# Decoder layer on one core: cross-attention weights scaled on GpSimd, first norms moved and shared, gate read by token

### What is the reference?

```python
x = _layernorm(x + _L0_xattn_ref(x, ctx_1024, ...), axis=-1)     # 16 heads of 16, 64 context rows
# cross-attention, for each batch and head:
att = jax.nn.softmax(jnp.einsum('bhtd,bhid->bhti', q, k) * (1.0 / np.sqrt(D)), axis=-1)
y = jnp.einsum('bhti,bhid->bhtd', att, v)
out = jnp.einsum('btc,oc->bto', y.transpose(0, 2, 1, 3).reshape(B, T, C), Wo) + bo
# then
x = x + _msa(_layernorm(x, ln1_w, ln1_b), w_qkv, w_proj)         # self-attention over 1024 tokens
x = x + _moe_mlp(_layernorm(x, ln2_w, ln2_b), gate_w, gate_b, w1, w2)
x = _layernorm(x)
```

### What does the change do?

In `cross_attention` the matmuls by ones go. VectorE sums the 64 exponentials of each head and takes 16 reciprocals, GpSimd scales the weights ahead of their transposes, and ScalarE copies the product into yT. Products and projection lag the scores by two slots; the projection takes a free half of bank 6. The norms of batch 0 start at slot 11 and are spread over single tiles. Behind the last slot the tiles of batch 0 are transposed and taken into xT, and VectorE makes the first norm of batch 1. In `project_and_attend` batch 0 therefore needs neither transposes nor copies, batch 1 no first norm, and of each second norm ScalarE makes four of eight tiles. The self-attention writes its results by token, so `gate` has no gather. Two of the eight loads of w2 move from `gate` to `route`, and some keep-awake matmuls are moved or cut. Three functions that nothing called are deleted.

```diff
+    shift = sb("shift", [P, TPB])
     U = 2 * KT
-    dve_steps, var_done, rstd_done, normed, xs_done, xT_done, xT_copied = (sem("c_" + n) for n in (
-        "dve_steps", "var_done", "rstd_done", "normed", "xs_done", "xT_done", "xT_copied"))
+    dve_steps, rstd_done, normed, xs_done, xT_done, xT_copied = (sem("c_" + n) for n in (
+        "dve_steps", "rstd_done", "normed", "xs_done", "xT_done", "xT_copied"))
     qk_done, high_done, rest_done, mid_done, low_done = (sem("c_" + n) for n in (
         "qk_done", "high_done", "rest_done", "mid_done", "low_done"))
     stored = [sem("c_stored0"), sem("c_stored1")]
     v_done, v_copied = sem("c_v_done"), sem("c_v_copied")
+    shift_done, xs_late = sem("c_shift_done"), sem("c_xs_late")
+    LATE = TPB // 2
...
             def scale(b, r):
-                pool.wait_ge(var_done, 2 * b + r + 1)
+                pool.wait_ge(dve_steps, 3 * (2 * b + r))
+                if r == 0:
+                    pool.wait_ge(xs_late, b)
                 pool.tensor_tensor(rstd[:, :], mv[:, :, 1], neg_half[:, :], ALU.pow).then_inc(rstd_done, 1)
 
             for b in range(B):
                 if b < B - 1:
-                    scale(b, 0)
+                    if b > 0:
+                        scale(b, 0)
                     scale(b, 1)
...
             def turn_tiles(b):
-                if b > 0:
-                    pe.wait_ge(xs_done, b)
+                pe.wait_ge(xs_done, b)
                 for n in range(TPB):
+                    if n == LATE:
+                        pe.wait_ge(xs_late, b)
...
-            turn_tiles(0)
...
+            def norm_late(b):
+                act.wait_ge(shift_done, b + 1)
+                need(act, xT_done, 2 * b)
+                for n in range(LATE, TPB):
+                    nm = act.activation(xs[:, n, :], X[:, (b + 1) * TPB + n, :], ACT.Identity, bias=shift[:, n:n + 1],
+                                        scale=rstd[:, n:n + 1])
+                nm.then_inc(xs_late, 1)
...
-            take_tiles(0, 0)
-            take_tiles(0, 1)
             for b in range(B):
                 for u in range(U):
                     if u >= 1:
                         middle(b, u - 1)
+                    if u == 2 and b < B - 1:
+                        norm_late(b)
                     high(b, u)
...
             def norm(b, r):
+
                 tiles = X[:, (b + 1) * TPB:(b + 2) * TPB, :]
-                dve.wait_ge(rstd_done, 2 * b + r + 1)
+                dve.wait_ge(rstd_done, 2 * b + r)
                 if r == 1:
-                    dve.wait_ge(xT_done, 2 * b + 2)
-                for n in range(TPB):
+                    dve.scalar_tensor_tensor(out=shift[:, :], in0=mv[:, :, 0], scalar=-1.0, in1=rstd[:, :],
+                                             op0=ALU.mult, op1=ALU.mult).then_inc(shift_done, 1)
+                    need(dve, xT_done, 2 * b)
+                for n in range(LATE if r == 1 else TPB):
                     tp = dve.tensor_scalar((tiles, xs)[r][:, n, :], tiles[:, n, :], mv[:, n, 0:1], rstd[:, n:n + 1],
                                            ALU.subtract, ALU.mult)
                 if r == 0:
                     tp.then_inc(normed, 1)
-                    dve.wait_ge(normed, b + 1)
+                    dve.wait_ge(normed, b)
                 else:
                     tp.then_inc(xs_done, 1)
...
             for b in range(B - 1):
-                first_half(b, 0)
-                second_half(b, 0)
-                norm(b, 0)
+                if b > 0:
+                    first_half(b, 0)
+                    second_half(b, 0)
+                    norm(b, 0)
+                remainder(b, 0)
                 first_half(b, 1)
-                remainder(b, 0)
                 second_half(b, 1)
                 remainder(b, 1)
                 norm(b, 1)
...
-                        y_all[:, ds(s - 3, 1), :, :].rearrange("p o (j r) d -> p (o j) r d", j=4), yt[:, :, :, 0:DK],
...
+    stats_n = sb("stats_n", [P, TPB, 6])
+    mv_n = sb("mv_n", [P, TPB, 2])
+    rstd_n = sb("rstd_n", [P, TPB])
...
-    SLOTS = NT + 3
-    CLOSES = 4
+    total_done, rec_done, weighed = (sem(n) for n in ("total_done", "rec_done", "weighed"))
+    probsT, probsT_copied, pv, yT_done, out_done, out_copied, res_done = (sem(n) for n in (
+        "probsT", "probsT_copied", "pv", "yT_done", "out_done", "out_copied", "res_done"))
+    SLOTS = NT + 2
+    CLOSE_FROM = 11
...
-            first = [("turn", m + 2)] if m + 2 < PAIRS else []
-            return first, [("query1", m + 1)] if m + 1 < PAIRS else []
-        return [], [("query0", m + 2)] if m + 2 < PAIRS else []
+            first = [("query1", m + 1)] if m + 1 < PAIRS else []
+            return first, [("turn", m + 2)] if m + 2 < PAIRS else []
+        return [("query0", m + 2)] if m + 2 < PAIRS else [], []
+
+    def close_stat_of(n):
+
+        return divmod(n - CLOSE_FROM, GT) if CLOSE_FROM <= n < CLOSE_FROM + 4 * GT else (None, 0)
...
+            def weigh(n):
+                pool.wait_ge(rec_done, n + 1)
+                alone(pool, spare)
+                pool.tensor_tensor(pr[:, n % 2, :, :], pr[:, n % 2, :, :],
+                                   rec[:, n % 2, :].unsqueeze(2).broadcast_to([P, H, C]), ALU.mult).then_inc(weighed, 1)
+
             power(0)
             power(1)
-            for m in range(2 * GT):
+            for m in range(GT):
+                add_bias(m)
+            power(2)
+            for m in range(GT, 2 * GT):
                 add_bias(m)
             for n in range(SLOTS):
                 g, r = n // GT, n % GT
-                if r == 0 and g + 2 < NG:
+                if r == 0 and 0 < g and g + 2 < NG:
                     power(g + 2)
+                if 0 <= n - 3:
+                    add_output(n - 3)
+                if 0 <= n - 1 < NT:
+                    weigh(n - 1)
                 if g + 2 < NG:
                     add_bias((g + 2) * GT + r)
-                if NT - TPB <= n < NT and n % 2 == 0:
-                    close_power(n % TPB // 2)
-                if 0 <= n - 3:
-                    add_output(n - 3)
+                c, k = close_stat_of(n - GT)
+                if c is not None and k == 0:
+                    close_power(c)
+            pool.wait_ge(close_var, 5)
+            pool.tensor_tensor(rstd_n[:, :], mv_n[:, :, 1], neg_half[:, :], ALU.pow).then_inc(close_rstd, 1)
+            add_output(NT - 1)
...
-                pe.wait_ge(probs, n + 1)
+                pe.wait_ge(weighed, n + 1)
...
             def products(n):
                 pe.wait_ge(probsT_copied, n + 1)
-                need(pe, yT_done, n)
-                for sums in range(2):
-                    for j in range(HP):
-                        jj = pair(j)
-                        at = 2 * DK * (jj % 4)
-                        mm = pe.matmul(ps[6][at:at + 2 * DK, sums * D + jj // 4 * P:sums * D + (jj // 4 + 1) * P],
-                                       (vblk[:, n // TPB, jj, :], ones_pair[:, :])[sums], prT[:, n % 2, j, :],
-                                       start=True, stop=True, skip_group_check=True)
+                need(pe, out_copied, n)
+                for j in range(HP):
+                    jj = pair(j)
+                    at = 2 * DK * (jj % 4)
+                    mm = pe.matmul(ps[6][at:at + 2 * DK, jj // 4 * P:(jj // 4 + 1) * P], vblk[:, n // TPB, jj, :],
+                                   prT[:, n % 2, j, :], start=True, stop=True, skip_group_check=True)
                 mm.then_inc(pv, 1)
 
-            def project(n, bank_used_by):
+            def project(n):
                 pe.wait_ge(yT_done, n + 1)
-                if bank_used_by:
-                    pe.wait_ge(piece_copied, NUMBER[bank_used_by[-1]] + 1)
-                need(pe, out_copied, n)
                 for k in range(KT):
-                    mm = pe.matmul(ps[7][:, 0:D], yT[:, n % 2, k, :], w_o[:, k, :], start=(k == 0), stop=(k == KT - 1))
+                    mm = pe.matmul(ps[6][:, D:2 * D], yT[:, n % 2, k, :], w_o[:, k, :], start=(k == 0), stop=(k == KT - 1))
                 mm.then_inc(out_done, 1)
 
-            stay_awake(pe, ident, ps[0], 24)
+            stay_awake(pe, ident, ps[0], 22)
             for p in EARLY:
                 if p == EARLY[4]:
                     pe.wait_ge(piece_copied, 1)
                 piece(p, ps[4 + NUMBER[p] % 4])
-            pe.wait_ge(ones_set, 3)
             for n in range(SLOTS):
                 if n < NT:
                     score(n)
-                turns, queries = pieces_of(n)
-                for p in turns:
-                    need(pe, out_copied, n - 2)
+                queries, turns = pieces_of(n)
+                for p in queries:
                     pe.wait_ge(piece_copied, NUMBER[p])
                     piece(p, ps[7])
+                if 0 <= n - 2:
+                    products(n - 2)
+                for p in turns:
+                    pe.wait_ge(piece_copied, NUMBER[p])
```

(198 more changed lines are left out.)

426 lines of the change are left out of this document (8 added, 418 removed).

### What does the profiler show before the change?

One profiled execution on the slowest core, in us unless ns is written; L12 is line 12 of the kernel. 1 busy time (PEld: TensorE's weight loads), 2 busy tenths in 40 slices (PEclk: granted clock), 3 DMA queues, 4 the chain that ended last, 5 costly groups with the idle time before them and its releaser, 6 DMA issues. The chain is left out here.

```text
span 1572.4 us, 45249 instructions
## 1 busy us (share of the span) xinstructions
PE 1501.7 (96%) x18762; PEld 1107.1 (70%) x18762; DVE 1134.4 (72%) x1703; ACT 879.7 (56%) x1608; POOL 379.6 (24%) x604
## 2 busy tenths in 40 slices
PE   7999999978899999999999999999998999999997
PEld 4656677655445666666666666666657889999997
DVE  5787798876868898988889898988855633333332
ACT  2223666654447888888888888888884311111111
POOL 4110332223431111111111111111111125454443
PEclk9999999998999999999999999999999989999999
DMA  6000000002341111111111111111105945656552
GB/s 203 1 21 11 11 2 2 2 1 78 107 159 42 43 35 43 36 41 38 39 39 38 41 36 43 35 42 37 39 13 157 284 161 204 201 194 212 186 214 67
DMA packets 80082, 124.12 MB, mean 79 GB/s; under 512 B 22243, under 2 KB 46949, under 8 KB 79878
## 3 DMA queue, kind: packets, MB, share of 16 engines
q1 hardware_dynamic: 74262, 105.87, 22.3%
q0 software_dynamic: 5616, 15.34, 2.6%
HBM read 94.66 MB, written 26.08 MB: 77 GB/s over the span
## 5 line engine op out<-in xcount | busy, mean ns | idle before, releaser
L548 DVE TENSOR_REDUCE sb_m_mx<-banks 128x1 f32<-128x1024 f32 x512 | 603.5, 1219 | 76.6 <-PE banks L307 68.7
L470 ACT ACTIVATE sb_m_pT<-banks 128x512 f32<-128x512 f32 x1024 | 556.4, 595 | 110.4 <-PE banks L336 99.4
L336 PE MATMUL banks<-sb_m_q,sb_m_k 99*32 99x512 bf16 x4096 | 467.2, 380 | 2.1 <-DMA sb_m_q<-sb_m_mx_parts 1.2
L307 PE MATMUL banks<-sb_m_k,sb_m_q 96*32 96x512 bf16 x4096 | 360.1, 379 | 0.8 <-DVE sb_m_mx L548 0.5
L351 PE MATMUL banks<-sb_m_pT,sb_m_v 128*32 128x256 f32 x4096 | 314.8, 378 | 0.7 <-ACT sb_m_pT L470 0.7
L336 PEld LDWEIGHTS banks<-sb_m_q,sb_m_k 99*32 99x32 bf16 x4096 | 178.0, 95 | 81.0 <-ACT sb_m_pT L470 6.1
L351 PEld LDWEIGHTS banks<-sb_m_pT,sb_m_v 128*32 128x32 f32 x4096 | 176.2, 109 | 59.8 <-ACT sb_m_pT L470 1.2
L307 PEld LDWEIGHTS banks<-sb_m_k,sb_m_q 96*32 96x32 bf16 x4096 | 158.5, 96 | 76.3 <-DVE sb_m_mx L548 5.6
L2484 ACT ACTIVATE sb_e_hT<-banks 128x512 f32<-128x512 f32 x78 | 46.6, 597 | 236.8 <-PE banks L2442 236.8
L228 POOL CAST sb_m_mx_parts<-sb_m_mxT 8x128 bf16<-8x128 f32 x64 | 18.1, 284 | 574.4 <-issue 563.5
L2442 PEld LDWEIGHTS banks<-sb_e_xT,w 128*128 128x128 f32 x1248 | 145.3, 192 | 3.4 <-DVE sb_e_xT L2494 1.5
(11 more groups left out here) (251 smaller groups left out, 1969.1 us busy)
## 6 DMA issues: line engine op xcount, KB each, us to landing
w<-in_w SPq DMA_DIRECT2D x47, 1024.0 KB, 5.2
sb_m_q<-q_parts SPq DMA_DIRECT2D x384, 32.0 KB, 1.8
sb_m_k<-k_parts SPq DMA_DIRECT2D x384, 32.0 KB, 1.8
q_parts<-sb_m_parts SPq DMA_DIRECT2D x24, 256.0 KB, 2.4
k_parts<-sb_m_parts SPq DMA_DIRECT2D x24, 256.0 KB, 2.4
X<-in_x SPq DMA_DIRECT2D x4, 1024.0 KB, 10.1
x_rows<-X SPq DMA_DIRECT2D x8, 512.0 KB, 8.3
z_rows<-sb_g_zs SPq DMA_DIRECT2D x8, 512.0 KB, 4.4
```

Source lines behind the costliest of these rows:

```text
L307: mm = pe.matmul(ps[2 * (k % 2) + h][c:c + 32, :], q_s[0:R, i, k * P + c:k * P + c + 32], k_s[0:R, i, h * 512:(h + 1) * 512], start=True, ...
L336: mm = pe.matmul(ps[rotating(use)][c:c + 32, :], k_s[:, i2, m * P + c:m * P + c + 32], q_s[:, i2, h * 512:(h + 1) * 512], start=True, stop ...
L470: act.activation(pT[:, m, h * 512:(h + 1) * 512], ps[rotating(f"b{m}{h}")][:, :], ACT.Exp).then_inc(exped, 1)
L548: dve.tensor_reduce(mx[:, par % 2, k:k + 1], pz[:, 2 * (k % 2):2 * (k % 2) + 2, :].rearrange("p q n -> p (q n)"), AX.X, ALU.max).then_inc( ...
```

### How long did it take before?

| | us |
|---|---|
| median of 3 runs | 1571.79 (1570.14 to 1575.17) |
| the profiled execution's own time | 1574.36 |
| its span in the profile | 1572.4 |
| TensorE busy (matmul) | 1501.7, 96% |
| VectorE busy | 1134.4, 72% |
| ScalarE busy | 879.7, 56% |
| GpSimd busy | 379.6, 24% |
| cross-attention, first output copy to last | 182.1 to 359.1 |
| self-attention, exponentials (1024 of 595 ns) | 556.4 |

### What happened to the run time?

The kernel now needs 1.0% less time.

| | before | after |
|---|---|---|
| median | 1571.0 us (1570.14 to 1575.17, 4 runs) | 1555.01 us (1552.98 to 1556.3, 4 runs) |
| ratio to before | | 0.990, 95% interval 0.9881 to 0.9918 |
| span in the profile | 1572.4 | 1552.5 |
| 24 intervals between the 32 subtractions, slots 0 to 24 | 131.1 | 126.9 |
| the last seven intervals | 44.2 | 35.6 |

The kernel is 16 us faster. The profiled executions differ by 19.9 us, of which 1.9 lie ahead of the changed code (the last addition of the autocorrelation ends 1.9 us earlier); the timed medians are the measure, the traces tell where. The "high part" is the first of the three bf16 parts of a unit of q or k (128x1024), taken by ScalarE.

The account below looks back on a forecast made before the run. A ring of subtract, exponential, sum and maximum was thought to limit a cross-attention slot. Slots less a longer drain 12 us, projection about 12, gate and route 3: 27 us less, 1545 us, range 1528 to 1563.

Parts of the forecast that it names:

- The sum: Whole kernel: 27 us less, from cross-attention with its drain, the projection, and gate and route.
- the forecast of 14 us ahead of the drain: Cross-attention's slots: the savings per slot before the 2 us for a longer drain, which leaves 12 us.
- 0.25 us off each of 24 slots: Cross-attention's first 24 slots: each 0.25 us shorter under the new ring.
- 1 us off each of the last eight: End of cross-attention, where batch 0's norms are added and VectorE is fuller: each slot 1 us shorter.
- VectorE's ring: New cross-attention slot: subtract, exponential, sum, maximum limit it; 4.9 us with the small reciprocal, 5.3 with hand-overs.
- The drain: End of cross-attention, after the last slot: 2 us longer.
- GpSimd's scaling: Cross-attention slot: GpSimd scales the weights in 2.14 us, judged by its 128x1024 subtraction, and this fits in the slot.
- the opposite case: Cross-attention: TensorE waits in order for GpSimd's scaling, slots grow to 6.6 us, time 1587; slower had chance 0.1.
- The projection: Projection of three batches, 86 us: some 20 us of work removed, but TensorE leaves room for only about 12.
- The 3 us for gate and route: Gate and route: 3 us less from the gather at the start and the moved loads.

### Why was the prediction right, and where it failed?

**The sum was forecast at 27 us, the kernel won 16.** The range, 1528 to 1563 us, held the time. The direction came from cross-attention, and there the forecast of 14 us ahead of the drain (0.25 us off each of 24 slots, 1 us off each of the last eight) was close: between the subtractions of its 32 tiles the trace has 4.2 us less in the first 24 intervals and 8.7 in the last seven. With the new cross-attention slots alone, the old projection and the old gate, the kernel took 1554.0 us against 1555.0 for the whole change. The slots are the outcome. That their size came out right is in part luck: the prediction knew how long the new slot would be, but not what had made the old one long, and it did not price the spreading of the norms, which shortened the last seven.

**The main cause is the 16 matmuls by ones of each slot, gone from TensorE.** The prediction named both what VectorE loses, a 1.75 us reciprocal, and what TensorE loses, and then reasoned from VectorE's ring alone. The runs tell the two apart. With those matmuls left out after the first slot and nothing else changed the kernel before was 10.2 us faster, and with as many put back the new kernel was 10.9 us slower. With the reciprocal cut from 1.75 to 0.26 us and TensorE's work unchanged the kernel before was 3 us faster, none of it in the first 24 intervals. In the middle the matmuls by ones explain the whole gain: intervals 2 to 24 take 128.4 us before, 120.6 in the kernel without them and 120.6 after the whole change. The ring of subtraction, exponential, sum, reciprocal and maximum is real, 5.04 us where the prediction had 5.3, but it is the floor that the slot reaches once TensorE is relieved.

**The second cause is the spreading of batch 0's norms**, which the prediction had only as a sum ("1 us off each of the last eight") and put down to VectorE's load. Spread over single tiles in the kernel before they won 5.5 us, with VectorE's work unchanged: four tiles at once (2.2 us on VectorE, four copies on ScalarE) made slots of 6.9 to 8.6 us, and one at a time mostly fits. The last seven intervals take 44.2 us before, 36.6 with the norms spread and 35.6 after the whole change. VectorE's load did count there: the short reciprocal took 4 us off these seven. 10.2 and 5.5 us are nearly the 16 already, which leaves little to the reciprocal; a kernel with just these two changes was not run.

**The drain**, from the last subtraction of the weights to the projection's first part of q, was forecast 2 us longer. It took 21.1 us for 22.7, with 16 tile transposes moved into it, but at a mean granted clock of 0.84 where the old one had 0.70; with the new slots and without those transposes it took 22.3 us at 0.69. At equal clock the term isn't known.

**GpSimd's scaling** of the weights was estimated at 2.14 us and took 1.90; it fits in the slot, and the opposite case, a slot grown to 6.6 us and 1587 us in all, did not come. (32 us on top of 1571.8 would be 1604; the prediction doesn't say what it takes off.)

**The projection is the step that failed.** The prediction took 12 us off its 86, from some 20 us of work removed and the room that TensorE's busy time left (86 less 75.3 is 10.7, which it took as about 12). It won nothing and lost a little: from its first part of q to the first maximum of the self-attention it takes 79.5 us before and 81.1 after, and 78.8 where the old projection stands behind the new slots, at the full granted clock in all three. A sum of busy times can't show what sets it, an order on GpSimd. Each unit of q or k (128 rows of 1024 tokens) is split in a high, a middle and a low bf16 part and stored, in two buffers taken in turn. The third unit's high part reuses the buffer of the first unit, so it waits for that store, the store waits for the low part, and GpSimd makes the low part only after the power (the inverse square root) of the second norm's variances, which waits for VectorE's statistics. From high part to high part that is 13.0 us before and 13.3 after. VectorE begins those statistics later than before, seen from the high part: it has put the remainder of the first unit ahead of them, and the power comes 6.0 us behind the high part where it came 5.6. So the norm that was taken away gave no earlier power; this last point is read from the timelines and was not tried. With the low part ahead of the power the kernel took 1548.1 us, 7 less.

**The 3 us for gate and route** are not shown: from the last exponential of the self-attention to the experts the kernels with the old gate took 98.0 to 100.6 us, and those with the new gate 97.3 to 99.3 (98.9 the whole change).

**What the prediction did not have** is the start: before the first slot VectorE stood 6.7 us waiting for a power that came after eight additions on GpSimd, and the change moves that power ahead. The first subtraction comes 3.8 us earlier, counted from the end of the autocorrelation. But the first interval is then 6.3 us long and not 2.7, so almost all of it is given back at once. With the power put back the new kernel was only 0.9 us slower, inside the noise: 1.3 us came back in the first interval and 2.9 in the drain, where TensorE ran at a higher granted clock, 1.00 for 0.84.

### What carries over to other kernels?

Before work is taken off an engine, ask whether the stage waits for that engine: here 16 small matmuls were worth three times as much as a reciprocal that takes more than twice their time. The busy share hinted at it (TensorE 96%, VectorE 88%) but can't decide it: TensorE was 96% busy with 1043 matmuls in 100 us and 95% with 802. A run that leaves the work out decides. In a stage with double buffers, follow one buffer round (write, split, store, reuse) through every engine's order of instructions; an instruction queued behind one that waits for something else, here a low part behind a power, costs more than the busy sums show. In this pipeline side work fitted better one tile a slot than four at a time.

### What did the hardware show that I had not expected?

**A VectorE instruction of 8 columns took 2.08 us.** It is the shift (minus the mean times the power) of the norm that VectorE and ScalarE share, made from two SBUF tiles. In the changed kernel it starts together with GpSimd's 2.1 us low part:

```profile
L522 DVE SCALAR_TENSOR_TENSOR sb_m_shift<-sb_m_mv,sb_m_rstd x3: 2078/2079/2085, 356.1 to 409.6; 128x8 f32<-128x8 f32 x3
```

With GpSimd idle at that point, in the kernel with the low part moved ahead of the power:

```profile
L523 DVE SCALAR_TENSOR_TENSOR sb_m_shift<-sb_m_mv,sb_m_rstd x3: 167/167/168, 355.9 to 403.1; 128x8 f32<-128x8 f32 x3
```

So it waited out GpSimd's whole instruction, 1.9 us on top of 0.17 us of work. The norm's tiles behind it are hit as well:

```profile
L526 DVE TENSOR_SCALAR y_all<-X,sb_m_mv,sb_m_rstd x12: 400/402/2292, 358.1 to 414.4; 128x256 f32<-128x256 f32 x12
```

Most take 0.40 us, but in the first batch the one that starts with GpSimd's second low part takes 2.29. Shift and four tiles take 5.25 us of VectorE there; in the kernel before the eight tiles of the same norm take 5.68. So ScalarE's half of the norm spares VectorE 0.4 us and not half; with the low part moved ahead shift and four tiles take 3.3 us. The Trainium skill, page "SBUF — State Buffer", section "SBUF: two separate sides", says that a VectorE instruction with two SBUF inputs and a GpSimd instruction that reads SBUF need the same port pair, and whichever starts first holds it to its end. The trace agrees with that rule, 2.08 us against 0.17. The sums, maxima and norm statistics of cross-attention keep their times (1.22, 1.18 and 0.42 us) though GpSimd works there for 69 of 100 us, which agrees with the page's section "Who interferes with whom": they have at most one input in SBUF.

**The granted clock of TensorE gave and took up to 3 us in the drain**, with the same work in both kernels: 0.66 of full speed between 332 and 337 us and 0.76 between 343 and 350 in the changed kernel, a mix of its two levels, 1.2 and 2.4 GHz, and the full 2.4 GHz in the same stretches of the work where the slots had begun 3.9 us later. The drain took 21.1 us in the former and 18.2 in the latter. In the 5 us before the first fall TensorE did the same in both, 28 matmuls in 2.89 us. What decides between the two is not shown; it wasn't tried. Over all kernels here but the one with the doubled products the drain took 18.2 us at a mean clock of 1.00, 19.4 at 0.82, 20.9 and 21.1 at 0.84, and 22.2 to 22.7 at 0.69 to 0.70.

**The reciprocal's time goes by columns**: 1.75 us for 256 and 0.25 us for 16, where a subtraction or a maximum of 1024 columns takes 1.22 us.
